# Five of 32 half panels turned during the second product of a graph layer

## The edit

27 half panels are turned before the second product, and five in it, one at the end of each of the first five pairs, with strips and turned half panels in buffers of their own in the memory of the first product's high parts. Between the low parts of the first product two or three turns stand, one of them directly ahead of the low part and one behind it. The queue asks for the next strips ahead of the store of the half panel just turned. In the last pair, a row block is normalised as soon as its statistics are there.

```diff
-    HALVES = [3, 3, 3, 3, 2, 3, 3, 3, 3, 3]
+    HALVES = [2, 3, 2, 2, 2, 3, 3, 3, 2]
+    LATE = 27
...
+        strips_late = at("strips_late", [P, NS, 2, P], F32, w_hi_at)
+        turned_late = at("turned_late", [P, CB, 2, P], F32, w_hi_at + SLOT)
...
+        def strips_of(h):
+            return strips[h % 2] if h < LATE else strips_late
+        def turned_of(h):
+            return turned[h % 2] if h < LATE else turned_late
...
-            for h in range(2 * NB):
+            for h in range(LATE):
+                sp.wait_ge(s_turn, 2 * h + 2)
+                if h + 2 < LATE:
+                    load_strips(h + 2)
                 keep_turned(h)
-                if h + 2 < 2 * NB:
-                    load_strips(h + 2)
             for e in range(2):
-                sp.wait_ge(s_kept[e], 16 * NB)
+                sp.wait_ge(s_kept[e], 16 * ((LATE + 1 - e) // 2))
...
             for i in range(PAIRS):
+                h = LATE + i
+                if h - 1 >= LATE and h - 1 < 2 * NB:
+                    keep_turned(h - 1)
+                if h < 2 * NB:
+                    load_strips(h)
                 if i + 1 < PAIRS:
+                    for e in range(2):
+                        if 2 * i + 4 > LATE // 2:
+                            sp.wait_ge(s_kept[e], 16 * (2 * i + 4))
                     for name in ("a21", "a22", "a11", "a12"):
                         load_side(i + 1, name)
...
             rest_low(1)
-            turn_some(HALVES[0])
+            turn_some(2)
             rest_low(2)
-            for n in range(len(HALVES) - 1):
+            for n in range(len(HALVES)):
                 turn_some(1)
                 if n == 0:
                     rest_low(3)
                 elif n >= 2:
                     rest_low(n + 2)
+                turn_some(1)
                 z_after(n)
-                turn_some(HALVES[n + 1] - 1)
+                turn_some(HALVES[n] - 2)
...
                     add_product(i, s)
+                    if s == 6 and turns:
+                        turn_some(1)
                     if 1 <= s <= 4 and i + 1 < PAIRS:
                         side_sum(i + 1, s - 1)
                     if s >= 5:
                         statistics(2 * i + s - 5)
                     side_low(7 * i + s + RING)
-                if i == PAIRS - 1:
-                    normalise(2 * i)
-                    normalise(2 * i + 1)
+                    if i == PAIRS - 1 and s >= 5:
+                        normalise(2 * i + s - 5)
```

More of the change, by code:

```diff
@@ L390, in load_strips @@
                 for s in (0, 2, 1, 3):
-                    sp.dma_start(strips[e][S * s:S * s + S].rearrange("p u g c -> p u (g c)"),
+                    sp.dma_start(strips_of(h)[S * s:S * s + S].rearrange("p u g c -> p u (g c)"),
                                  a_strips[m, e, s]).then_inc(s_strip[e], 16)
@@ L396, in keep_turned @@
                 sp.wait_ge(s_turn, 2 * h + 2)
-                sp.dma_start(scratch[m, e], turned[e].rearrange("p t g c -> p t (g c)")).then_inc(s_kept[e], 16)
+                sp.dma_start(scratch[m, e], turned_of(h).rearrange("p t g c -> p t (g c)")).then_inc(s_kept[e], 16)
             def load_side(i, name):
@@ L965, in turn @@
                 dve.wait_ge(s_strip[e], 64 * (h // 2 + 1))
-                if h >= 2:
+                if h > LATE:
+                    dve.wait_ge(s_kept[1 - e], 16 * ((h - 1) // 2 + 1))
+                elif h >= 2:
                     dve.wait_ge(s_kept[e], 16 * (h // 2))
                 for g in range(2):
-                    nc.vector.transpose(turned[e][:, :, g].rearrange("p t (q u) -> p u t q", u=NS),
-                                        strips[e][:, :, g].rearrange("p u (t b) -> p u t b", b=S)).then_inc(s_turn, 1)
+                    nc.vector.transpose(turned_of(h)[:, :, g].rearrange("p t (q u) -> p u t q", u=NS),
+                                        strips_of(h)[:, :, g].rearrange("p u (t b) -> p u t b", b=S)).then_inc(s_turn, 1)
             turns = list(range(2 * NB))
```

## The program it belongs to

```python
def adjacent_mat(adj):
    adj = adj + jnp.eye(adj.shape[0])
    deg = jnp.sum(adj, axis=1)
    dinv = jnp.where(deg > 0, deg ** (-0.5), 0.0)
    return dinv[:, None] * adj * dinv[None, :]

# x: 2048 x 512, A: 2048 x 2048 (the adjacency, passed twice), float32
adj = adjacent_mat((A + A.T) * 0.5)
y = (A @ adj) @ x
out = layernorm(x + y, eps=1e-5)
```

## Where the time went without the edit

| what | value |
|---|---|
| median of 3 runs | 423.3 us (422.6 to 424.07) |
| profiled execution, its time and its span | 423.37 us, 421.6 us |
| TensorE busy | 386.7 us (92%) |
| VectorE busy | 311.5 us (74%) |
| ScalarE, GpSimd busy | 171.7 us, 110.8 us |
| turns: 64 transposes of 128x512, 1087 ns each | 64.1 us; 32.4 us idle before them, ended by the strips' DMA |
| subtraction of a side's low part, 128x1024 | 1.22 us |
| addition of a product, 128x256 | 0.42 us |
| a side read back (a from turned_rows), issue to landing | 3.3 us median |

### One profiled run, no edit

The page is one execution under the profiler, slowest core; times in us unless marked ns, Lnnn a source line. Parts: engine busy times, 40 slices in busy tenths (PEclk is TensorE's granted clock), DMA queues, the critical chain, the costliest instruction groups (busy, mean ns, idle before and its releaser), DMA issues.

```text
span 421.6 us, 6765 instructions
## 1 busy us (share of the span) xinstructions
PE 386.7 (92%) x2457; PEld 347.3 (82%) x2457; DVE 311.5 (74%) x514; ACT 171.7 (41%) x254; POOL 110.8 (26%) x162
## 2 busy tenths in 40 slices
PE   7899999999999889999899157999999999999993
PEld 7787887888888668877687057999999999999993
DVE  1777878877696687966666186988898888888733
ACT  1655545513344444433220053363545455454520
POOL 1157556612252332312130021121121203030301
PEclk9999999999999969999999758999999999999998
DMA  7999864485566867778786892173837464746001
GB/s 230 339 341 328 230 197 152 155 270 159 173 212 194 277 216 226 253 245 269 238 271 218 199 247 59 51 201 101 203 114 204 119 196 125 194 131 170 26 25 51
DMA packets 69009, 80.15 MB, mean 190 GB/s; under 512 B 6256, under 2 KB 55280, under 8 KB 68976
## 3 DMA queue, kind: packets, MB, share of 16 engines
q1 hardware_dynamic: 68976, 79.72, 63.6%
HBM read 58.72 MB, written 20.97 MB: 189 GB/s over the span
## 4 chain that ended last, share of the span: by engine, by line
PE 59%; DVE 15%; DMA 9%; issue 7%; SPq 6%; POOL 2%; ACT 2%; POOLq 0%; DVEq 0%; ACTq 0%
PE ps L546 17%; PE ps L548 17%; PE ps L547 17%; DMA strips<-adj 6%; DVE turned L969 6%; SPq L391 4%; PE ps L582 3%; DVE store_lo L941 3%; PE ps L590 2%; DVE store_lo L945 2%; POOL store L497 2%; DVE z_early_r L945 1%; DMA store<-adj 1%; SPq L407 1%; PE ps L552 1%
## 5 line engine op out<-in xcount | busy, mean ns | idle before, releaser
L546 PE MATMUL ps<-store_lo,ring 128*128 128x256 f32 x328 | 93.7, 286 | 2.8 <-DVE xy L1076 2.8
L547 PE MATMUL ps<-store_lo,ring 128*128 128x256 f32 x328 | 93.7, 286 | 0.0
L969 DVE STREAM_TRANSPOSE turned<-strips 128x512 f32<-128x512 f32 x64 | 64.1, 1087 | 32.4 <-DMA strips<-adj 32.4
L546 PE MATMUL ps<-u_hi,w_hi 128*128 128x512 f32 x176 | 71.4, 405 | 6.7 <-DVE store_lo L941 6.7
L547 PE MATMUL ps<-u_lo,w_hi 128*128 128x512 f32 x176 | 69.7, 396 | 0.0
L548 PE MATMUL ps<-u_hi,store_lo 128*128 128x512 f32 x176 | 69.5, 395 | 0.0
L546 PEld LDWEIGHTS ps<-store_lo,ring 128*128 128x128 f32 x328 | 63.8, 195 | 3.0 <-DVE s_r L1063 3.0
L547 PEld LDWEIGHTS ps<-store_lo,ring 128*128 128x128 f32 x328 | 63.8, 195 | 0.0
L811 ACT ACTIVATE ring<-a 128x1024 fp32r<-128x1024 f32 x32 | 33.8, 1058 | 63.5 <-PE ps L548 37.1
L546 PE MATMUL ps<-z_early_r,ring 128*128 128x256 f32 x120 | 34.8, 290 | 14.0 <-DVE a_lo_r L1063 14.0
L546 PEld LDWEIGHTS ps<-u_hi,w_hi 128*128 128x128 f32 x176 | 33.8, 192 | 15.4 <-issue 8.8
(11 more groups left out here) (123 smaller groups left out, 804.5 us busy)
## 6 DMA issues: line engine op xcount, KB each, us to landing
strips<-adj SPq DMA_DIRECT2D x128, 128.0 KB, 3.3
turned_rows<-turned SPq DMA_DIRECT2D x32, 512.0 KB, 3.0
a<-turned_rows SPq DMA_DIRECT2D x128, 128.0 KB, 3.3
u_x<-x SPq DMA_DIRECT2D x16, 256.0 KB, 5.2
xy<-x SPq DMA_DIRECT2D x16, 256.0 KB, 3.0
out<-xy SPq DMA_DIRECT2D x16, 256.0 KB, 3.7
lots_s<-adj SPq DMA_DIRECT2D x13, 256.0 KB, 4.2
col_slot<-adj SPq DMA_DIRECT2D x6, 448.0 KB, 7.3
```

The source lines that it names most:

```text
L546: nc.tensor.matmul(out_, hi, mov_hi, start=first, stop=False, skip_group_check=onto)
L547: nc.tensor.matmul(out_, hi, mov_lo, start=False, stop=False, skip_group_check=onto)
L969: nc.vector.transpose(turned[e][:, :, g].rearrange("p t (q u) -> p u t q", u=NS), strips[e][:, :, g].rearrange("p u (t b) -> p u t b", b=S ...
```

## Forecast, written ahead of the run

TensorE's waits were taken as the bound: 6.7 us for low parts in the first product, 14.0 and 2.8 us behind it. Savings of 14 + 4 + 2 - 1 + 0.5, about 19 us, gave 404.5 us, range 400 to 412.

## Timing with the edit

The kernel now needs 3.5% more time.

The changed kernel takes 436.8 us (435.9 to 441.0 in four runs), against 423.0 us for the kernel before beside it: 1.035 of its time, interval 1.028 to 1.042. The forecast was 404.5 us. The profiled execution has a span of 435.0 us, against 421.6 us.

A forecast was written before the change was run, and what follows sets the result against it.

The forecast's parts named there:

- VectorE's work, 16.3 us of a pair's 20.2: Second product's pairs: five late turns, 2.1 us each, add about 10.7 us to VectorE and fit; four low-part buffers hide bunching.
- the wait between the products: TensorE's 14.0 us until the second product's first low part: vanishes, the last early turn ending some 20 us before the first product.
- The way to a slower kernel: Late turns, waiting for strips, hold back additions by 5 us in each of five pairs: about 429 us; slower 0.04.
- 4 us from the first product: First product: of TensorE's 6.7 us in five waits for low parts, 4 us taken back, with fewer turns ahead.
- The 2 us of clock that were forecast behind the wait: After the long wait between products, granted clock was 0.77 against 1.00 later; about 2 us of that is saved.
- The wait for the first addition: Second product's start: TensorE's 2.8 us wait until VectorE has added stays and grows to near 3.7 us, 1 us worse.
- The end: Kernel's tail: normalising earlier takes 0.5 us off.

## Review

### Why the prediction was wrong

The main cause, stated outright: the change puts the store of each late turn (a half panel turned on VectorE at the end of a pair), and the request for the next strips, ahead of the next pair's sides (operands of the second product, read back from HBM) in SyncE's queue. The store has to wait until VectorE has turned, at the end of a pair, and everything behind it waits too. With the sides moved ahead in the queue, and every other engine's instructions in the order of the changed kernel, the time fell from 436.8 us to 403.5 us, and TensorE's waits for additions from 26.0 us in six to 2.2 us in one.

**The step that failed.** The prediction summed VectorE's work, 16.3 us of a pair's 20.2, found room for 2.1 us of turning, and took a pair as undisturbed from that. The room was there, and the sum of the work was right: with the sides moved ahead, the same five turns stand in the same places in VectorE's order, VectorE is busy for 118.3 of 130 us there (18.4 of 20.2), and TensorE waits for nothing in those pairs. What was left out is that VectorE also needs data at a certain time. In the kernel before, the queue asked for the next pair's sides during the pair ahead; in the changed one it asked some 11 us later (261.4 us against 250.5 us with the sides ahead). VectorE, which works in order, stood 7.8 us in front of the sum of two sides in the second pair. The additions behind that sum came late, and TensorE waits for those.

**How the loss adds up.** Between the changed kernel and the one with the sides ahead lie 33.2 us, or 32.2 us between the spans of the two profiled executions. TensorE's waits for additions explain 23.8 us (26.0 - 2.2). Behind the first pair's wait, up to the last addition, TensorE was busy for 165.2 us with the same 1296 matmuls that took it 157.2 us with the sides ahead, 8.0 us more. First the changed kernel, then the other (busy us and instructions of PE, PEld, DVE, ACT and POOL; clock; DMA share; GB/s):

```profile
240.40:429.60 189.20, 165.17 (x1296) 164.13 (x1296) 134.72 (x176) 71.70 (x78) 31.28 (x43) 0.93 0.48 129
```

```profile
240.13:397.30 157.17, 157.17 (x1296) 157.02 (x1296) 135.10 (x176) 71.75 (x78) 31.29 (x43) 0.99 0.54 155
```

The granted clock there was 0.93 against 0.99. TensorE had stood for 2.1 to 6.6 us in each of five pairs, and after each of these waits the granted clock was the lower of its two levels, 1.2 GHz rather than 2.4, for a time: it was 0.50 from 378.9 to 381.0 us, just behind the wait of 2.1 us, and matmuls of 256 columns started every 0.21 us there instead of every 0.12 us. The Trainium skill (TensorE: Matmul & The Clock Gate, Part 1) describes a clock that is lowered when the engine has been idle and restored by work; the trace agrees in the 0.50 behind the wait and the 1.00 later. The prediction knew this cost from the wait between the products, and did not foresee it here.

**The way to a slower kernel.** The forecast named additions held back by about 5 us in each of five pairs, 429 us, and gave a slower result a chance of 0.04. The size of the waits was nearly right, 24.0 us over five pairs. Its carrier was not: no late turn waited for its strips. With the loss of clock left out, even these 429 us came out too low. The store's wait and the strips' requests share the delay: with only the strips moved behind the sides, the time was 426.0 us and the five waits 13.9 us, so the store's wait alone still costs more than half.

**What held.** Taking five turns out of the first product does pay. With the queue put right, the kernel takes 0.953 of the time of before (0.950 to 0.957), 19 us less. In the profiled executions 17.7 us of that lie ahead of the second product, which starts at 229.7 us instead of 247.4 us, and 1.1 us at the end. That this comes from the number of turns, and not from their new places, is shown by the run with all 32 turned early in the new order: 424.6 us, with 8.4 us of waits for low parts in the first product and 14.8 us between the products.

**Luck in the sum.** The forecast was also 19 us, but it was made up otherwise. It took 14 us from the wait between the products and 4 us from the first product. With the sides ahead, the wait gave back 6.9 us and the first product 10.7 us. The waits for low parts in the first product fell from 6.7 us to nothing, and the matmuls of the first product were faster as well. From 100 us to about its end, TensorE was busy for 126.3 us at a granted clock of 0.97 in the kernel before, and for 122.7 us at 1.00 in the changed one. First before, then changed (busy us and instructions of PE, PEld, DVE, ACT and POOL; clock; DMA share; GB/s):

```profile
100.00:233.00 133.00, 126.33 (x542) 102.60 (x540) 94.88 (x128) 46.59 (x85) 36.37 (x40) 0.97 0.71 229
```

```profile
100.00:223.00 123.00, 122.74 (x544) 101.25 (x542) 86.72 (x120) 46.16 (x85) 39.03 (x40) 1.00 0.68 219
```

The 2 us of clock that were forecast behind the wait did not come there: from the second product's first matmul to the first one behind its next wait 10.4 us pass in the kernel before, in the changed one and with the sides ahead.

**A term that was mis-sized.** The wait between the products was to vanish, because the last early turn would end 20 us before the first product. It ended about 10 us before it (212.4 us against 222.7 us), and 7.2 us of the 14.0 us stayed. The turn itself came 17.5 us earlier than in the kernel before, where the first product ended at 233.3 us; but the first product came to its end 10.6 us earlier too. The chain that ended last shows what follows on that turn in the changed kernel (start us, length us):

```profile
210.36 2.00 DVE turned L989 x2
212.45 2.60 DMA turned_rows<-turned
...
220.18 3.95 DMA a<-turned_rows
...
227.47 1.22 DVE s L1077
```

Store, twelve issues and landing take 11.7 us, from 212.45 to 224.1 us. Behind them come a high part and the split of the first product's result on ScalarE and GpSimd, and VectorE's sum and low part. From the turn's end to the second product's first matmul 17.6 us pass, as good as the 17.5 us of the kernel before, so a lead of 10.4 us leaves 7.2 us of waiting, and the second product starts when that chain allows and not when the first one ends. Part of the late end of the turn is the change's own: with the strips asked for ahead of the store, VectorE waited 18.8 us in total for stores to land before it could turn again. With the store put back ahead (and the sides ahead in the queue), the last early turn ended at 209.1 us and the wait between the products was 3.9 us instead of 7.1 us. Its gain in time was not resolved, 401.9 us against 403.5 us with overlapping intervals.

**The first pair and the end.** The wait for the first addition was forecast to grow from 2.8 to 3.7 us; it was 2.0 us. That is no gain: the 10.4 us from the second product's first matmul to the end of this wait are the same as before, and TensorE was merely longer over the matmuls ahead of it, 8.4 us against 7.7 us, where the forecast took 5.8 us. The end became 1.2 us shorter, where 0.5 us were forecast.

### What to carry to other kernels

When work is moved to a place where an engine has room, also follow the transfers that it brings: on a queue that waits in order, a store that depends on the end of a stage holds up every load behind it, so loads that are wanted soonest go ahead of stores that must wait. Busy time tells whether work fits, but not whether its data is there; read for each sum when its operands are asked for, in the kernel before and in the one planned. And a new wait on TensorE can cost more than its length: here 24.0 us of waits in five pairs went with 8 us of slower matmuls. Where a chain that starts at one engine's last piece of work sets the start of the next stage, forecast when that piece ends, and count the stage's start from there.

### What the runs showed of the hardware

With waits of 2.1 to 6.6 us, one in each of five pairs, the mean granted clock from 252 to 382 us was 0.90; without them, with TensorE's instructions in the same order, it was 1.00. A wait of 2.0 us in the first pair of the changed kernel was followed by a granted clock of 1.00 (240.4 to 252.0 us), one of 2.1 us in a later pair by 0.50 (378.9 to 381.0 us), so the length of a wait alone does not tell what the clock does. And asking for loads ahead of a store on the same queue is not free for the store: the stores of turned half panels took 3.7 us from issue to landing in the median with four strip requests just ahead of them, against 3.0 us with the store ahead, in the kernel before and in the changed one with that order put back.
